# Blocks 2 and 4 and eleven of fourteen down chunks as high and low parts, made by ScalarE and GpSimd

**Profiler page.** How to read it: one execution, slowest core, us unless ns; L and a number is a source line. 1 busy time by engine, 2 the same in 40 slices (tenths; PEclk the granted TensorE clock), 3 DMA queues, 4 the chain that set the end, 5 groups by cost and what they waited for, 6 DMA issues and landing times.

```text
span 51.4 us, 916 instructions; the slowest of 8 cores (50.7 to 51.4 us)
## 1 busy us (share of the span) xinstructions
PE 46.2 (90%) x321; PEld 34.9 (68%) x321; DVE 30.9 (60%) x95; ACT 22.4 (44%) x42; POOL 21.1 (41%) x33
## 2 busy tenths in 40 slices
PE   0999899998999899999998989999999999999700
PEld 0999687976875755664335866886589889888300
DVE  2444567969969959960846787799899425000210
ACT  0770351958659398688442031550423253113000
POOL 5205046499999999999995005000000000000000
PEclk9999999999999999999999999999999999999999
DMA  0598989999999899999810000000000000000011
GB/s 0 137 239 155 227 272 239 318 332 332 317 308 326 288 341 351 358 279 346 279 73 13 0 0 0 0 0 0 0 0 0 0 0 0 0 0 0 0 50 52
DMA packets 2595, 7.24 MB, mean 141 GB/s; under 512 B 416, under 2 KB 1568, under 8 KB 2464
## 3 DMA queue, kind: packets, MB, share of 16 engines
q1 hardware_dynamic: 2304, 6.94, 45.2%
q10 hardware_dynamic: 288, 0.26, 1.6%
HBM read 7.07 MB, written 0.13 MB: 140 GB/s over the span
## 4 chain that ended last, share of the span: by engine, by line
PE 73%; DMA 9%; ACT 7%; DVE 3%; issue 1%; SPq 1%
PE MR L832 12%; DMA xtok<-x_dram 9%; PE S L798 8%; PE ST L625 7%; PE ST L616 6%; PE ST L798 5%; PE AV L679 4%; ACT probs L370 4%; PE MR L668 3%; PE S L620 3%; PE S L806 3%; PE S L808 3%; PE S L807 3%; PE MR L673 2%; PE MR L679 2%; PE ST L822 2%
## 5 line engine op out<-in xcount | busy, mean ns | idle before, releaser
L462 DVE TENSOR_REDUCE S<-S 128x4 f32<-128x1024 f32 x8 | 9.8, 1226 | 1.2 <-PE S L620 1.2
L616 PE MATMUL ST<-idle 128*128 128x256 f32 x40 | 8.4, 375 | 1.4 <-DVE idle L428 1.2
L616 PEld LDWEIGHTS ST<-idle 128*128 128x128 f32 x40 | 7.4, 274 | 2.0 <-DVE idle L428 1.2
L370 ACT ACTIVATE probs<-ST 128x1024 f32<-128x1024 f32 x7 | 7.2, 1024 | 2.0 <-PE ST L625 1.8
L334 POOL TENSOR_TENSOR wgu_lo<-wgu,wgu_hi 128x960 fp32r<-128x960 f32 (+1 forms) x4 | 7.0, 1754 | 0.3
L832 PE MATMUL MR<-wd,hT 128*128 128x256 f32 (+1 forms) x28 | 6.7, 379 | 0.0
L832 PEld LDWEIGHTS MR<-wd,hT 128*128 128x128 f32 (+1 forms) x28 | 4.9, 190 | 0.6
L798 PE MATMUL S<-wgu,cT 128*128 128x256 f32 (+2 forms) x16 | 4.5, 426 | 0.2 <-DVE cT L503 0.2
L625 PE MATMUL ST<-qm,ks 32*128 32x256 f32 x32 | 4.0, 324 | 0.3 <-ACT qm L366 0.2
L620 PE MATMUL S<-ks,qs 32*128 32x256 f32 x32 | 3.9, 325 | 0.0
L679 PE MATMUL AV<-probs,vt 128*32 128x256 f32 x48 | 3.8, 391 | 0.0
(11 more groups left out here) (122 smaller groups left out, 81.5 us busy)
## 6 DMA issues: line engine op xcount, KB each, us to landing
wd<-wd_dram SPq DMA_DIRECT2D x1, 1792.0 KB, 19.5
wgu<-wgu_dram SPq DMA_DIRECT2D x2, 512.0 KB, 14.0
wgu<-wgu_dram SPq DMA_DIRECT2D x1, 960.0 KB, 10.2
wgu<-wgu_dram SPq DMA_DIRECT2D x1, 832.0 KB, 12.6
wgu<-wgu_dram SPq DMA_DIRECT2D x1, 712.0 KB, 7.7
ys<-ys_dram SPq DMA_DIRECT2D x1, 256.0 KB, 5.5
xs<-xs_dram SPq DMA_DIRECT2D x1, 256.0 KB, 6.0
cst<-consts_dram SPq DMA_DIRECT2D x1, 170.0 KB, 4.5
```

The costliest lines, as they stand in the source:

```text
L370: act.activation(probs[:, 2 * p:2 * p + 2, :, :].rearrange("p h c t -> p (h c t)"), whole(ST2), ACT.Exp).then_inc(exp_done, 1)
L462: dve.tensor_reduce(maxima_of(p), S[p % 2][:, :, :].rearrange("p h (c s) -> p (h c) s", s=L), AX.X, ALU.max, negate=True).then_inc(s_max, 1)
L616: pe.matmul(ST2[:, 0, 0:256], idle[:, 0:128], idle[:, :], start=True, stop=True)
```

**Timings so far.**

| | before |
|---|---|
| median of 3 runs | 53.19 us (53.18 to 53.34) |
| the profiled execution's own time | 53.38 us |
| its span on the slowest core (50.7 to 51.4 over the eight) | 51.4 us |
| TensorE matmul busy | 46.2 us (90%) |
| VectorE busy | 30.9 us (60%) |
| ScalarE busy | 22.4 us (44%) |
| GpSimd busy | 21.1 us (41%) |

**Reference program.**

```python
x = x + tanh(g_xattn[0]) * xattn(layernorm(x), ctx_2048)   # 128 channels in 16 heads, softmax over 256
h = layernorm(x)                                           # (8*128, 256)
scores = softmax(h @ gate_weight.T)                        # 8 experts, 4 groups; best 2 groups, best 2 experts kept
g = einsum('th,nfh->ntf', h, gate_w)                       # 8 experts x 176
u = einsum('th,nfh->ntf', h, up_w)
e = einsum('ntf,nhf->nth', silu(g) * u, down_w)
routed = einsum('nth,tn->th', e, wmat)
shared = silu(h @ sh_gate_w.T) * (h @ sh_up_w.T) @ sh_down_w.T   # 352 wide
x = x + tanh(g_ffn[0]) * (routed + shared)
```

**Change tried.** Blocks 2 and 4 join blocks 1 and 3 in the three-matmul form. ScalarE makes their high parts and GpSimd their low ones. The down weights of chunks 0 to 10 (blocks 0 to 3) get high and low parts the same way, and so does the turned activation: ScalarE's copy writes the high part, VectorE subtracts for the low part. GpSimd takes over `cT_lo` from VectorE. The turn of block 1 moves ahead of down 0, which now also waits for `w8_done`. Some of the router's small tiles move from SBUF to PSUM, with `gs` and `m8` also written a second time there. Several tiles share the SBUF of tiles no longer used.

```diff
-SPLIT = (1, 3)
+SPLIT = (1, 2, 3, 4)
+POOL_HIGH = (1, 3)
+ACT_HIGH = (2, 4)
+LOW_ORDER = (1, 3, 2, 4)
+DOWN_SPLIT = NB - 1
+NS = (FIRST[NB - 1]) // 128
...
+        sc, gs_too, m8_too = MR[:, 0, 0:8], MR[:, 0, 8:12], MR[:, 0, 16:24]
+        rk8, wk, nl = MR[:, 0, 24:32], MR[:, 0, 32:40], MR[:, 0, 40:41]
+        cmp4 = MR[:, 0, 64:96].rearrange("p (i j) -> p i j", j=8)
+        cmp8 = MR[:, 0, 128:256].rearrange("p (i j) -> p i j", j=16)
...
+            def low_weights(j, up):
+                dst = split_columns(j, up)
+                pool.tensor_tensor(wgu_lo[:, dst], wgu[:, part_columns(j, up)], wgu_hi[:, dst].bitcast(F32),
+                                   ALU.subtract).then_inc(wgu_split, 1)
+
+            def low_down_weights(j):
+                c = slice(chunks_of(j)[0], chunks_of(j)[-1] + 1)
+                pool.wait_ge(wd_high, j + 1)
+                pool.tensor_tensor(wd_lo[:, c, :], wd[:, c, :], wd_hi[:, c, :].bitcast(F32), ALU.subtract).then_inc(wd_split, 1)
+
+            for j in POOL_HIGH:
                 split_weights(j)
+            pool.wait_ge(x1T_done, 3)
+            low_weights_behind_scalar(2, 0)
+            pool.wait_ge(cT_high, 1)
+            pool.tensor_tensor(cT_lo[:, :, :], cT[:, :, :], cT_hi[:, :, :].bitcast(F32), ALU.subtract).then_inc(cT_split, 1)
             pool.wait_ge(f_ve, 1)
             pool.tensor_tensor(frs[:, :], fve[:, :], mhalf[:, :], ALU.pow).then_inc(f_rstd, 1)
+            low_weights_behind_scalar(2, 1)
+            for up in range(2):
+                low_weights_behind_scalar(4, up)
+            for j in range(DOWN_SPLIT):
+                low_down_weights(j)
...
+            high_weights(2)
             act.wait_ge(c_done, 3)
             act.activation(cT_hi[:, :, :], cT[:, :, :], ACT.Copy).then_inc(cT_high, 1)
+            high_weights(4)
+            high_down_weights(0)
...
             gate_tanh(0)
             gate_tanh(1)
+            high_down_weights(1)
             gate_tanh(2)
+            high_down_weights(2)
             act_copy(0)
             gate_tanh(3)
+            high_down_weights(3)
             act_copy(1)
             gate_tanh(4)
...
-            dve.wait_ge(cT_high, 1)
-            dve.tensor_tensor(cT_lo[:, :, :], cT[:, :, :], cT_hi[:, :, :].bitcast(F32), ALU.subtract).then_inc(cT_split, 1)
...
+            def low_turned(j):
+                c = chunks_of(j)
+                dve.wait_ge(hT_done, j + 1)
+                dve.tensor_tensor(hT_lo[:, c[0]:c[-1] + 1, :],
+                                  turned(j)[:, 0:128 * len(c)].rearrange("p (c w) -> p c w", w=W),
+                                  hT_hi[:, c[0]:c[-1] + 1, :].bitcast(F32), ALU.subtract).then_inc(hT_split, 1)
...
             for j in range(2, NB):
                 gate_block(j)
+                low_turned(j - 2)
                 up_block(j)
+            low_turned(DOWN_SPLIT - 1)
...
+                if j == 0:
+                    pe.wait_ge(w8_done, 1)
+                if j < DOWN_SPLIT:
+                    pe.wait_ge(wd_split, j + 1)
+                    pe.wait_ge(hT_split, j + 1)
+                    for c in chunks_of(j):
+                        pe.matmul(y_bank, hT_hi[:, c, :], wd_hi[:, c, :], start=(c == 0), stop=False)
+                        pe.matmul(y_bank, hT_hi[:, c, :], wd_lo[:, c, :], start=False, stop=False)
+                        pe.matmul(y_bank, hT_lo[:, c, :], wd_hi[:, c, :], start=False, stop=False)
...
             act_turn(0)
             gate_up(3)
+            act_turn(1)
             down(0)
-            act_turn(1)
             gate_up(4)
```

More of the change, by code:

```diff
@@ L109, in flamingo_kernel @@
         q = sb("q", [128, GROUPS, L])
[L110 to L114, removed]
+        rounded = sb("rounded", [128, 5, GROUPS, L], F32R)
+        qn, qs, qm, kn, ks = (rounded[:, n, :, :] for n in range(5))
         vtok = sb("vtok", [128, TC, W])
@@ L138, in flamingo_kernel @@
         shw = sb("shw", [W, 1])
-        nl = sb("nl", [W, 1])
         nm = sb("nm", [W, 1])
@@ L143, in flamingo_kernel @@
         er = sb("er", [W, 1])
-        sc = sb("sc", [W, EXPERTS])
         gs = sb("gs", [W, 4])
-        cmp4 = sb("cmp4", [W, 4, 2 * 4])
         rk4 = sb("rk4", [W, 4])
         m8 = sb("m8", [W, EXPERTS])
-        cmp8 = sb("cmp8", [W, 8, 2 * 8])
-        rk8 = sb("rk8", [W, EXPERTS])
-        wk = sb("wk", [W, EXPERTS])
         w8 = sb("w8", [W, EXPERTS])
@@ L157, in flamingo_kernel @@
         wd = sb("wd", [128, NC, L])
+        wd_hi = sb("wd_hi", [128, NS, L], F32R)
+        later = rounded[:, :, :, :].rearrange("p n g l -> p (n g l)")
+        wd_lo = later[:, 0:NS * L].rearrange("p (c l) -> p c l", l=L)
         act_ = sb("act_", [W, FPAD])
-        th = sb("th", [W, RING, max(BLOCKS)])
-        tmp = sb("tmp", [W, RING, max(BLOCKS)])
-        hT = sb("hT", [128, NC, W])
+        spent = probs[:, :, :, :].rearrange("p h c t -> p (h c t)")
+        th, tmp = (spent[:, n * RING * max(BLOCKS):(n + 1) * RING * max(BLOCKS)].rearrange("p (r f) -> p r f", r=RING)
+                   for n in range(2))
+        hT = sb("hT", [128, NC - NS, W])
+        hT_hi = later[:, NS * L:NS * (L + W)].rearrange("p (c w) -> p c w", w=W)
+        hT_lo = sb("hT_lo", [128, NS, W], F32R)
         yo = sb("yo", [W, L])
@@ L172, in flamingo_kernel @@
         wd_in, out_done = sem("wd_in"), sem("out_done")
-        wgu_high, wgu_split, cT_high, cT_split = (
-            sem(n) for n in ("wgu_high", "wgu_split", "cT_high", "cT_split"))
+        wgu_high, wgu_act_high, wgu_split, cT_high, cT_split = (
+            sem(n) for n in ("wgu_high", "wgu_act_high", "wgu_split", "cT_high", "cT_split"))
+        wd_high, wd_split, hT_split = (sem(n) for n in ("wd_high", "wd_split", "hT_split"))
         idle_set, mxs_set, mean_set, act_set, zero_set, mhalf_set, vt_set, gates_done, identr_set = (
@@ L329, in split_weights, with low_weights_behind_scalar @@
                 for up in range(2):
-                    done = 2 * SPLIT.index(j) + up
-                    src, dst = wgu[:, part_columns(j, up)], split_columns(j, up)
-                    pool.tensor_copy(wgu_hi[:, dst], src).then_inc(wgu_high, 1)
+                    done = 2 * POOL_HIGH.index(j) + up
+                    dst = split_columns(j, up)
+                    pool.tensor_copy(wgu_hi[:, dst], wgu[:, part_columns(j, up)]).then_inc(wgu_high, 1)
                     pool.wait_ge(wgu_high, done + 1)
-                    pool.tensor_tensor(wgu_lo[:, dst], src, wgu_hi[:, dst].bitcast(F32), ALU.subtract).then_inc(wgu_split, 1)
-            for j in SPLIT:
+                    low_weights(j, up)
+            def low_weights(j, up):
+                dst = split_columns(j, up)
+                pool.tensor_tensor(wgu_lo[:, dst], wgu[:, part_columns(j, up)], wgu_hi[:, dst].bitcast(F32),
+                                   ALU.subtract).then_inc(wgu_split, 1)
+            def low_weights_behind_scalar(j, up):
+                pool.wait_ge(wgu_act_high, 2 * ACT_HIGH.index(j) + up + 1)
+                low_weights(j, up)
+            def low_down_weights(j):
[3 more added lines that the diff above has]
+            for j in POOL_HIGH:
                 split_weights(j)
+            pool.wait_ge(x1T_done, 3)
+            low_weights_behind_scalar(2, 0)
+            pool.wait_ge(cT_high, 1)
+            pool.tensor_tensor(cT_lo[:, :, :], cT[:, :, :], cT_hi[:, :, :].bitcast(F32), ALU.subtract).then_inc(cT_split, 1)
             pool.wait_ge(f_ve, 1)
             pool.tensor_tensor(frs[:, :], fve[:, :], mhalf[:, :], ALU.pow).then_inc(f_rstd, 1)
+            low_weights_behind_scalar(2, 1)
[3 more added lines that the diff above has]
+                low_down_weights(j)
         @block.scalar
@@ L394, in _, with high_weights, high_down_weights @@
             act.activation(avsb[:, GROUPS - 1, :], av_bank(GROUPS - 1), ACT.Copy).then_inc(last_sb, 1)
+            def high_weights(j):
+                act.wait_ge(w_in[j], 16)
+                for up in range(2):
+                    act.activation(wgu_hi[:, split_columns(j, up)], wgu[:, part_columns(j, up)],
+                                   ACT.Copy).then_inc(wgu_act_high, 1)
+            def high_down_weights(j):
+                c = chunks_of(j)
+                if j == 0:
+                    act.wait_ge(wd_in, 16)
+                act.activation(wd_hi[:, c[0]:c[-1] + 1, :], wd[:, c[0]:c[-1] + 1, :], ACT.Copy).then_inc(wd_high, 1)
+            high_weights(2)
             act.wait_ge(c_done, 3)
             act.activation(cT_hi[:, :, :], cT[:, :, :], ACT.Copy).then_inc(cT_high, 1)
+            high_weights(4)
+            high_down_weights(0)
             def gate_tanh(j):
@@ L413, in act_copy @@
                 c = chunks_of(j)
-                act.activation(hT[:, c[0]:c[-1] + 1, :], turned(j)[:, 0:128 * len(c)], ACT.Copy).then_inc(hT_done, 1)
+                dst = hT_hi[:, c[0]:c[-1] + 1, :] if j < DOWN_SPLIT else hT[:, :, :]
```

(51 more changed lines are left out.)

**Forecast.** The prediction took TensorE's sum of passes to bound the end of the kernel. Shorter passes save 1.8 us, less 0.3 us of new waits: net gain 1.5 us, so 51.7 us, range 51.1 to 52.6 us.

**Effect.** New time over old: 0.968, so faster.

The changed kernel takes 0.968 of the time of the kernel before (95% interval 0.962 to 0.975): 51.65 and 51.67 us against 53.18 to 53.34 us, 1.5 us less. The median of all its four executions is 52.39 us.

What follows compares the result with a forecast made beforehand.

Steps and rivals of the forecast that it cites:

- Blocks 2 and 4: TensorE's gate and up products there: twelve passes each, 2.26 us (0.53 less) and 1.40 us (0.33 less).
- 1.8 us of shorter passes: Saving on TensorE's chain: 0.53 us in block 2, 0.33 us in block 4, 0.95 us in the down matmuls.
- 0.3 us of new waits: Allowance for TensorE waiting at the turn of block 1 and where low turned parts follow copies.
- The down term: TensorE's down matmuls: eleven chunks fall from 0.435 us to 0.35 us each, 0.95 us less together.
- a stall at the turn of block 1: Ahead of down 0, the turn wants block 2's bank just as its gate product ends; within 0.3 us of waits.
- Block 2's gate product: VectorE step delayed by the later power: ends near 39 us where it ended at 38.2 us.
- GpSimd's schedule: GpSimd starts near 28.7 us, 13.7 + 0.6 + 0.7 us of work, ends near 43.6 us, before down 3 at 45.0.
- The power: GpSimd's 0.66 us step ends about 0.4 us later, delaying the router and block 1's products on VectorE.
- The rival of stretched VectorE work: GpSimd's stream stretches VectorE's tail work by a third, products about 3 us late, kernel 54.4 us; slower given 0.08.

**Why the prediction was right in the main and where its sum was off.**

**The cause.** The kernel is faster because TensorE, which sets the end of the feed-forward part, does three rounded passes (fp32r matmuls on high and low parts) in place of a plain float32 product, and is delayed by only 0.13 us. The stage, from the first product of block 0 to VectorE's last step, shrank from 18.80 to 17.26 us. With blocks 2 and 4 back to plain matmuls it was 18.10 us, with the down chunks back it was 17.96 us, and the two parts, 0.84 and 0.70 us, make up the whole 1.54 us. With every high and low part made but plain matmuls kept, it was 18.80 us again.

**The time and its sum.** The forecast was 51.7 us, from 1.8 us of shorter passes less 0.3 us of new waits. Measured was 51.65 to 51.67 us, with 1.69 us of shorter passes less 0.13 us of one wait (1.56 us, 0.02 us off the 1.54 us of the stage by rounding). That the net came out so close was luck: both terms were too large, by 0.11 and 0.17 us. On another chip the changed kernel took 52.29 us at best.

**Blocks 2 and 4** were right: 2.27 and 1.40 us, where 2.26 and 1.40 us were forecast from the length of a pass of 256 and 480 columns.

**The down term was too large.** Eleven chunks were to save 0.95 us (its rounded figures, 0.435 and 0.35 us a chunk, make 0.94). TensorE spent 0.71 + 1.43 + 1.06 + 0.72 = 3.92 us on their 33 passes, 0.119 us each, where the forecast took 0.116 us from a long run in block 3. In the kernel before they took 4.76 us as 22 plain matmuls of 0.216 us. That is 0.84 us saved. Why a pass is 1 to 2% longer there than in blocks 3 and 4 stays open.

**The waits were too many, and placed wrong.** The forecast looked for a stall at the turn of block 1, and where the low parts of the turned activation follow ScalarE's copies. Block 2's gate product on VectorE did slip by 0.5 us, to 38.72 us against about 39 us forecast, but the turn wanted it only at 39.08 us, and no low part came late. The one wait was elsewhere: the last six plain matmuls took 1.44 us, since ScalarE's copy of the last turned chunks ended at 45.53 us and the down matmuls of block 3, which run ahead of them, had become 0.15 us shorter. With the last turn moved forward they took 1.31 us, which shows the wait; the move itself cost 0.26 us at a VectorE product, so the order as it is stands as the better one.

**GpSimd's schedule** was forecast to end at 43.6 us and ended at 43.18 us, 1.8 us before the down matmuls of block 3 wanted its last part. The power, GpSimd's short step for the router, came 0.4 us later than before, as forecast.

**The rival of stretched VectorE work** (54.4 us) did not come true, but the danger was real. The forecast put the stretch at nothing without a reason from its rows, and so far as its argument goes, that this held is luck; it did not see what kept the danger away. No VectorE operation grew beside GpSimd's: the router steps at issue take 0.16 to 0.18 us. Each reads at most one tile from SBUF. With the router's small tiles in SBUF, and not an instruction more, five of these steps took 0.96 to 1.95 us, 6.8 us more in all (1.77 + 0.78 + 1.15 + 1.77 + 1.33). The last four of them ended 0.02 to 0.04 us behind the GpSimd operation that was running when they began. TensorE stood still for 5.0 us, and the kernel took 59.2 to 59.9 us, against 53.3 to 53.6 us for the kernel before on the same chip. So the placement in PSUM adds nothing to the 1.54 us, which the passes make up alone, and the change would be a loss of 6 us without it.

The Trainium skill, "SBUF — State Buffer", section "Who interferes with whom", says that a VectorE instruction with two SBUF inputs contends with a GpSimd instruction that reads SBUF, and that the pair of ports which the two engines share is an exclusive lock, so that the order of issue decides which of them is blocked. The runs agree for VectorE: steps of 0.16 to 0.18 us took up to 1.95 us and ended with GpSimd's operation, while one with a PSUM input kept its 0.51 us. No run here shows GpSimd blocked for long: three of its subtractions took 4.50 us beside these steps and 4.48 us without.

The Trainium skill, "FP8 and Floating Point Precision", section "TensorE Precision Notes", counts four passes for a true float32 product. The trace is in line with it but does not show the four one by one: a plain product of 256 columns takes 0.433 us here, 3.6 times the 0.119 us of a rounded pass. Three passes in place of that page's four would save a quarter (an estimate); measured is 0.84 of 4.76 us, 18%.

**What to carry to other kernels.**

When one engine is busy to the end and others idle, price the cheaper form of its work by rows of the same kernel that already have it, and then check each new feed against the moment when it is wanted. Look at what two engines share as well: here a GpSimd stream beside a chain of small VectorE steps was free while the steps on two tiles had one of them in PSUM, and cost 6.8 us on VectorE when five had both in SBUF. Moving the small tiles to PSUM was enough. Where a group of matmuls is shortened, look at the next wait that it used to cover; here ScalarE's last copy came out of its cover by 0.13 us.

**What the runs showed of the hardware.**

- VectorE steps on 1 to 16 columns with both inputs in SBUF took 0.96 to 1.95 us beside GpSimd's subtractions, against 0.16 to 0.18 us with an input in PSUM; GpSimd's own operations were not lengthened (4.50 against 4.48 us for three). Two SBUF inputs are not the only case: a step that scales 8 columns from SBUF to SBUF took 0.49 us and ended at 35.40 us, where GpSimd's operation ended at 35.39 us, against 0.23 us when it wrote to PSUM. A reduction of 8 columns from SBUF to SBUF took 0.15 us beside GpSimd, so it was not lengthened.
- GpSimd's subtractions kept their pace beside a VectorE that was busy 4.75 of 5 us (35 to 40 us): 5,504 columns in 13.1 us (1.95 + 4.48 + 6.70), 2.4 ns each, where 512 columns had taken 1.27 us in the kernel before.
- A router step with an input in PSUM is no slower than it was with both in SBUF while GpSimd was idle: 0.22 us for a comparison of 64 columns in both kernels.
- After TensorE had stood still for 5.0 us, its granted clock was 0.67 and then 0.64 of full speed over the next two stretches of 5 us, so part of them at the 1.2 GHz level, and a rounded pass of 256 columns took 0.215 us in place of 0.119 us until 48.4 us. The stage of that core grew by 8.2 us, from 17.25 to 25.49 us: 5.2 us of waits, and 3.0 us for the rest, nearly all work at the lower clock.
